# Three pairs of PSUM banks instead of two for the gate and up chains of a quantized FFN

## The edit

Chunk i takes the pair `PSW[0]`, `PSW[1]` or `PSW[3]` by i modulo 3, gate in the lower and up in the upper half, in place of the two pairs of `PSW[0]` and `PSW[1]`. The gate chain waits for the SiLU of chunk i-3, the up chain for the product of chunk i-3. The first three chunks wait for the sums of the stage before to leave their banks. The first two chains of the next stage, which write `PSW[3]`, now wait for the SiLU and the product of chunk 95, the last one. Number, shape and order of all instructions on all engines stay.

```diff
+        def gate_bank(i):
+            return PSW[(0, 1, 3)[i % 3]][:, 0:512]
+
+        def up_bank(i):
+            return PSW[(0, 1, 3)[i % 3]][:, 512:1024]
...
                     i = tt * 6 + c
-                    b = 2 * (i % 2)
                     e.wait_ge(ft_ld[c].at("ffn"))
-                    e.wait_ge(ac.at("ffn", "silu", i - 2) if i >= 2 else dv.at("mlp", "sum", 12 + (0, 1, 3)[i]))
-                    chain([PS[b][:, 0:w]], [XQT[tt % 2][:, ft * 128:ft * 128 + 128] for ft in range(FT)],
+                    e.wait_ge(ac.at("ffn", "silu", i - 3) if i >= 3 else dv.at("mlp", "sum", 12 + (0, 1, 3)[i]))
+                    chain([gate_bank(i)[:, 0:w]], [XQT[tt % 2][:, ft * 128:ft * 128 + 128] for ft in range(FT)],
                           [[gate_up(c, 0, ft)] for ft in range(FT)]).then_inc(*mm.inc("ffn", "g", i))
-                    if i >= 2:
-                        e.wait_ge(dv.at("ffn", "h", i - 2))
-                    chain([PS[b + 1][:, 0:w]], [XQT[tt % 2][:, ft * 128:ft * 128 + 128] for ft in range(FT)],
+                    if i >= 3:
+                        e.wait_ge(dv.at("ffn", "h", i - 3))
+                    chain([up_bank(i)[:, 0:w]], [XQT[tt % 2][:, ft * 128:ft * 128 + 128] for ft in range(FT)],
                           [[gate_up(c, 1, ft)] for ft in range(FT)]).then_inc(*mm.inc("ffn", "u", i))
...
                     elif i >= 2:
                         e.wait_ge(ac.at("flow", i - 2))
+                    else:
+                        e.wait_ge(dv.at("ffn", "h", 95) if i else ac.at("ffn", "silu", 95))
...
-                    h.activation(HB[tt % 2][c // 2][:, c % 2 * 512:c % 2 * 512 + w], PS[2 * (i % 2)][:, 0:w], AF.Silu
+                    h.activation(HB[tt % 2][c // 2][:, c % 2 * 512:c % 2 * 512 + w], gate_bank(i)[:, 0:w], AF.Silu
...
-                        h.tensor_tensor(hb, PS[2 * (i % 2) + 1][:, 0:cw], hb, op=ALU.mult).then_inc(*dv.inc("ffn", "h", i))
+                        h.tensor_tensor(hb, up_bank(i)[:, 0:cw], hb, op=ALU.mult).then_inc(*dv.inc("ffn", "h", i))
```

## What the kernel has to compute

```python
x = ln(x + L0_attn(x))          # linear attention and a GELU MLP
x = ln(x + L0_ffn(x))           # the stage of the change
x = ln(x + L1_attn(x))          # causal softmax attention
x = ln(x + L1_ffn(x))

def fp4_quant_dequant(x):       # blocks of 16 along the last dimension
    scale = max(max(abs(xb)) / 6, 1e-12)
    return GRID[searchsorted(MID, abs(xb / scale))] * sign(xb) * scale

def fp4_linear(x, w): return einsum('bsk,nk->bsn', q(x), q(w))   # q = fp4_quant_dequant

def L0_ffn(x):                  # x 2048 x 1024 per core, w_gate and w_up 2816 x 1024
    gate, y = fp4_linear(x, w_gate), fp4_linear(x, w_up)
    return fp4_linear(silu(gate) * y, w_down)                    # w_down 1024 x 2816
```

## Where the time went without the edit

| what | before |
|---|---|
| time, median of 3 | 2163.55 us |
| profiled execution | 2162.28 us |
| span of the profiled slowest core | 2160.7 us |
| TensorE busy | 1950.6 us (90%) |
| VectorE busy | 1358.8 us (63%) |
| ScalarE busy | 816.3 us (38%) |
| mean granted clock over the cores | 0.975 to 0.98 |

### One profiled run, no edit

How to read it: one execution, slowest core, us unless ns; L and a number is a source line. 1 busy time by engine, 2 the same in 40 slices (tenths; PEclk the granted TensorE clock), 3 DMA queues, 4 the chain that set the end, 5 groups by cost and what they waited for, 6 DMA issues and landing times.

```text
span 2160.7 us, 29892 instructions; the slowest of 8 cores (2141.7 to 2160.7 us)
## 1 busy us (share of the span) xinstructions
PE 1950.6 (90%) x10052; PEld 834.4 (39%) x10052; DVE 1358.8 (63%) x2291; ACT 816.3 (38%) x1151; POOL 433.2 (20%) x584
## 2 busy tenths in 40 slices
PE   4989898989999998979999999999989988988997
PEld 1333344444444444434444444443333332223443
DVE  2668755655564736388888888833643535666785
ACT  1563333571433324012122112225666667662111
POOL 5221233205241514200000000022212113220000
PEclk9999899999999999989999999999999999999999
DMA  9994469838575579772122222385000107103211
GB/s 142 166 168 91 87 135 187 150 72 245 136 223 161 182 189 198 192 127 41 34 47 56 42 44 57 64 129 93 1 1 11 50 1 133 35 29 75 83 49 69
DMA packets 286709, 215.62 MB, mean 100 GB/s; under 512 B 224992, under 2 KB 229344, under 8 KB 286048
## 3 DMA queue, kind: packets, MB, share of 16 engines
q1 hardware_dynamic: 245120, 110.93, 24.6%
q0 software_dynamic: 41440, 102.80, 23.3%
HBM read 177.50 MB, written 41.42 MB: 101 GB/s over the span
## 4 chain that ended last, share of the span: by engine, by line
PE 57%; DVE 19%; issue 7%; ACT 7%; DMA 6%; POOL 2%; SPq 1%; DVEq 1%; ACTq 0%; POOLq 0%
PE ps L350 30%; PE ps L467 9%; ACT BIG L808 4%; DVE BST L893 3%; PE ps L534 3%; PE ps L560 3%; PE ps L531 2%; PE ps L537 2%; PE ps L528 2%; PE ps L578 2%; DVE QSC L1090 2%; DVE QG L1082 2%; PE ps L585 1%; DMA ROT<-w_gate 1%; SPq L1474 1%
## 5 line engine op out<-in xcount | busy, mean ns | idle before, releaser
L350 PE MATMUL ps<-BIG 128*128 128x512 f16 x4608 | 1032.3, 384 | 110.5 <-DMA BIG<-Wq 28.1
L350 PEld LDWEIGHTS ps<-BIG 128*128 128x128 f16 x4608 | 449.6, 99 | 672.2 <-issue 190.3
L808 ACT ACTIVATE BIG<-ps 128x1024 f16<-128x1024 f32 (+1 forms) x320 | 269.4, 901 | 104.3 <-PE ps L560 104.1
L467 PE MATMUL ps<-BIG 128*128 128x512 f16 x1024 | 224.4, 381 | 8.1 <-ACT BIG L753 4.0
L350 PE MATMUL ps<-BIG,KVN 128*128 128x512 f16 (+1 forms) x768 | 159.9, 367 | 22.5 <-DVE bct L1140 21.3
L1420 POOL TENSOR_TENSOR BIG<-BIG,consts_b_s 128x256 f16<-128x256 f16 x128 | 87.7, 700 | 370.2 <-ACT BIG L808 369.6
L467 PEld LDWEIGHTS ps<-BIG 128*128 128x128 f16 x1024 | 100.0, 98 | 130.7 <-issue 13.8
L753 ACT ACTIVATE BIG<-ps,consts_f_s 128x512 f16<-128x512 f32 x128 | 86.5, 684 | 143.0 <-PE ps L350 142.6
L560 PE MATMUL ps<-BIG 64*128 64x512 f16 (+3 forms) x640 | 103.7, 351 | 33.0 <-ACT BIG L808 32.5
L1307 POOL TENSOR_TENSOR bct<-bct,QG 128x1024 f16<-128x1024 f16 (+1 forms) x57 | 106.7, 1872 | 97.9 <-DVE bct L878 97.5
L350 PEld LDWEIGHTS ps<-BIG,KVN 128*128 128x128 f16 x768 | 74.8, 99 | 108.1 <-issue 35.6
(11 more groups left out here) (206 smaller groups left out, 2364.8 us busy)
## 6 DMA issues: line engine op xcount, KB each, us to landing
BIG<-w2scr SPq DMA_DIRECT2D x128, 256.0 KB, 5.4
wgoA<-bct POOLq DMA_DIRECT2D x33, 256.0 KB, 5.0
w2scr<-W POOLq DMA_DIRECT2D x32, 256.0 KB, 7.3
BIG<-W POOLq DMA_DIRECT2D x32, 256.0 KB, 19.3
y<-BIG SPq DMA_DIRECT2D x16, 512.0 KB, 2.6
XST<-w_gate POOLq DMA_DIRECT2D x12, 512.0 KB, 9.9
BIG<-xT POOLq DMA_DIRECT2D x32, 128.0 KB, 23.4
ROT<-w_gate POOLq DMA_DIRECT2D x8, 512.0 KB, 11.8
```

Source lines behind the costliest of these rows:

```text
L350: last = h.matmul(bank, lhs[j], rhs[j][b], start=(j == 0), stop=(j == n - 1 and extra is None))
L467: last = h.matmul(DB[j][half], blk(G3, k2, 512, j * 128, j * 128 + 128), blk(WAB, k2 % 8, 1024, half * 512, half * 512 + 512), start=(k2 = ...
L808: h.activation(prob(n)[:, :, q0:512], PSW[n % 2][:, :].rearrange("p (h c) -> p h c", c=512)[:, :, q0:512], AF.Exp).then_inc(*ac.inc("attn" ...
```

## Forecast, written ahead of the run

TensorE and VectorE were taken to hold each other up in this stage; 15.4 us of VectorE's waits, 1.2 us for one more tile and 2.6 us for the last leg make 19 us, less about 1 us: 2146 us, range 2140 to 2156 us.

## On the chip

The edit saved 0.64% of the run time.

The kernel after the change takes 2147.56 us, the median of 6 runs, beside 2162.32 us before. The ratio is 0.9936 with a 95% interval of 0.9914 to 0.9957, that is 13.8 us less, between 9.3 and 18.6 us. Medians in this document cover all executions, also some in which one die ran at a lower clock; the ratios leave those out and are the numbers to go by.

The account below looks back on a forecast made before the run.

Parts of the forecast that it names:

- The size: Whole kernel: 2146 us, range 2140 to 2156 us; faster by over 0.3% given 0.90, within 0.3% 0.07, slower 0.03.
- VectorE's waits: VectorE before finish in this stage: 15.4 us of waiting in 13 tiles, 1.2 us each, would vanish.
- The period: Time per tile in this stage: from about 31 us to about 29.8 us, set by a never idle VectorE.
- TensorE's waits: TensorE's 38.9 us of waits in the stage shrink only by what VectorE saves, plus once 2.6 us.
- The last leg: End of the stage: 2.6 us gained once from the shorter last leg, plus 1.2 us for one tile behind the window.
- Behind the stage: Just after the stage: about 1 us lost waiting for the awk load; attention, bound by TensorE, keeps the gain.
- the strongest way to the other side: Attention: less idle TensorE gets a lower clock; 1% of 750 us leaves about 2158 us, 3% 2170 us; no own chance given.
- Who sets the pace: In the stage after the change: VectorE is never idle and sets the period; the down projection ends some 1.5 us early.
- the mechanism and its two legs: TensorE behind the third chunk's read: 68 matmuls and 13.14 us become 52 and about 10.5 us with a third pair.
- the extra tile: The one tile behind the profiled window: 1.2 us more of VectorE's wait saved.

## Looking back

### Why the prediction was right, and which of its terms were off

The main cause, stated outright: with two pairs, the up chain of chunk 4 (the fifth of a tile's six chunks) stood behind VectorE's reading of the third chunk, called the third product here, and TensorE needed 68 matmuls and 13.14 us from there to the end of the down projection. VectorE waits for that end before `finish`, its step that adds the down projection to the rows. With a third pair only 52 matmuls and 10.53 us are left, which is less than VectorE needs to get there, so VectorE's wait is gone and the tile takes 30.15 us in place of 30.99. Putting that single wait back, with all three pairs in place, gave 1.0012 of the time before (0.9961 to 1.0064) and a stage of 501.4 us, against 0.9936 (0.9914 to 0.9957) and 481.9 us for the change and 499.4 us before it: the whole gain hangs on it.

Point by point:

- **The size.** 2146 us was forecast, 17.6 us less than the 2163.55 us before; 2147.56 us was measured, and a ratio that means 13.8 us less (9.3 to 18.6). In the profiled execution the stage is 17.5 us shorter in the median of the cores. The interval of the whole time holds both numbers. The first 900 us, which the change does not touch, move the slowest core by about as much as the two differ: the cores reached the stage between 904.7 and 921.6 us before and between 898.1 and 924.2 us after, and the slowest core of the profiled execution came to it 3.7 us later (924.2 for 920.5 us). That this is why 13.8 us and not 17.5 were measured is not shown.
- **VectorE's waits.** They were put at 15.4 us, the sum of 13 idle times before finish. Measured, the stretch from the start of the stage to the thirteenth finish is 14.8 us shorter: 2.2 us up to the first finish (64.6 to 62.3 us), and 12.6 us in the 12 distances behind it (375.9 to 363.3 us). The sum of idle times overstates a little, as each holds 0.10 us that is left in the kernel after the change too.
- **The period.** 29.8 us was forecast and 30.1 us measured. The wait was taken as 1.2 us a tile, an average; the idle time was 0.95 us in most tiles, 0.85 us without the 0.10 us that stays, and 2.10 us in three. This step was off: the average mixed two kinds of tile.
- **The clock.** The forecast did not see that the lower clock was part of the gain. On the slowest core, two tiles before the change ran 1.4 us longer, 2.8 us of the 12.6; behind gaps of 2.36 and 2.37 us TensorE resumed and was then granted 1.2 GHz for some 3 us, which lengthened the leg that VectorE waited for. After the change the gaps are 0.31 and 0.99 us in a plain tile and the granted clock is 1.00 through the middle of the stage on all cores. The tiles of the longer kind came back when the up chain of chunk 4 was made to wait as before. The Trainium skill, page "TensorE: Matmul & The Clock Gate", section "What's actually happening", has the rule: "the default state is throttled, and activity releases the throttle". The trace agrees in part: in the middle of the stage 0.50 was granted only behind gaps of 2.01 us or more, and 1.00 again once TensorE had worked on, but most gaps of that length (85 of 104 on the eight cores) had no fall behind them. Whether the shorter gaps keep the clock up was not tried separately. A fall can now be hidden under VectorE's work, as one at the start of the stage is in the kernel after the change (TensorE, a window of it, and VectorE's first finish, core 3):

```profile
966.90 18.27 PE L356 MATMUL ps<-BIG 128*128 128x512 f16 x84 [4.84 <-DVE XST L1147]
```

```profile
968.30:969.30 1.00, 1.00 (x4) 0.30 (x2) 0.79 (x3) 0.00 (x0) 0.00 (x0) 0.50 1.03 188
```

```profile
986.57 1.29 DVE L1136 TENSOR_TENSOR ROT<-ps,BIG 128x512 f16<-128x512 f32 x2
```

Before the change the same gap of 4.84 us and the same lower clock left VectorE 2.10 us idle before its first finish, in place of 0.95 us in a plain tile.
- **TensorE's waits.** They were to shrink by what VectorE saves and by the shorter last leg, that is by the whole gain of the stage. The two large rows of its waits for VectorE fell by only 11.3 us, from 38.9 to 27.6 us, and the rest came in part from its busy time: 457.16 us in the stage before, 453.40 us after, for the same matmuls at a mean granted clock of 0.98 and 0.99 (window, its length, busy time and instructions of each engine, granted clock, DMA share, GB/s). The forecast had no such term.

```profile
920.50:1419.90 499.40, 457.16 (x2188) 213.99 (x2187) 425.82 (x654) 97.94 (x142) 4.25 (x8) 0.98 0.31 58
```

```profile
924.20:1406.20 482.00, 453.40 (x2187) 212.78 (x2186) 424.95 (x654) 97.68 (x142) 4.25 (x8) 0.99 0.31 60
```

- **The last leg.** 1.2 us for one more tile and 2.6 us for the shorter leg at the end were added. The 2.6 us came: from the third product of tile 14 on, TensorE runs without a wait to the end of the stage, 192 matmuls in 39.05 us in place of 208 in 41.65 us. The 1.2 us did not, since in just that stretch VectorE's wait is not on the path. This term was counted once too often.
- **Behind the stage.** 1 us was taken off for the weights of attention, which TensorE already waited for. No loss is to be seen: that wait was 2.7 us for one block before and 1.2 and 1.1 us for two blocks after, and the stretch to the first exponential is 52.6 us before and 52.0 us after. The rest of the run kept its time (685.7 and 685.2 us), so the loss by a lower clock in attention, put forward as the strongest way to the other side, did not come. Its sums were off as well: 1% and 3% of 750 us are 7.5 and 22.5 us, which makes 2154 and 2169 us, not 2158 and 2170.
- **Who sets the pace.** The claims that VectorE works without a pause after the change, that TensorE's leg then ends some 1.5 us early (1.9 us measured), and that TensorE's waits are then harmless, held. Leaving one VectorE operation out in two of three quantizations, 1.0 us a tile, moved nothing with two pairs (ratio 1.0021, 0.9977 to 1.0066; VectorE's idle time before finish 1.95 us for 0.95) and shortened the stage by 14.2 us with three. Splitting the six banks as two for gates and four for ups gave 0.9928 (0.9886 to 0.9971), the same as the change: the third gate bank was not needed, and a deeper ring of ups did not shorten the tile (30.13 us).

So the mechanism and its two legs were right. Two terms were mis-sized, in opposite directions: VectorE's waits and the extra tile were put at 16.6 us and measured 14.8 us, and 1 us was taken off for the weights, where none was lost. The two errors partly cancelled, which is luck: the forecast was 18 us and the stage came out 17.5 us shorter.

### What to carry to other kernels

When two engines alternate, count the work that stands between the last wait of one and the event that the other waits for; one more buffer pays where it moves a chain from behind that wait to before it, here 16 matmuls (2.6 us) out of a leg of 68 (13.1 us). The chain of waits shows such a leg as one piece with a count (68 matmuls), and the count tells which chains to move. Once the engine that looked less busy is never idle, further buffers only move the other's waits, and the next microsecond is to be found in its own operations, which before the change would have given nothing.

The Trainium skill, page "Perfetto Trace Analysis", section "Optimization Strategy", reads a gap that repeats on the engine which should be saturated as a sign that there may be too few buffers for the next tile. The trace agrees: TensorE, busy 28.84 us of 31.0, had one gap of about 2 us in every tile, and a third up bank took it apart. Such gaps are worth something only while the other engine waits too: TensorE still waits some 17.3 us between 1016 and 1370 us after the change, and with four up banks the tile took as long.

### What the runs showed of the hardware

- In the kernel before, TensorE had a gap of 2.01 to 2.37 us in every tile in the middle of the stage. Behind 19 of these 104 gaps, 2 or 3 on each core, it was granted 0.50 of the clock, about 1 us (0.8 to 1.3) after it had resumed and for some 3 us. Each such fall made the tile 1.4 us longer, as VectorE waits behind TensorE there. The length of the gap does not tell which: on cores 0 to 3 and 6 the falls came behind the gaps of 2.36 and 2.37 us (and three behind 2.01 or 2.02 us), on cores 4, 5 and 7 behind gaps of 2.01 and 2.02 us only. In the middle of the stage the kernel after, the one with two gate and four up banks and the one with three pairs and less VectorE work had gaps of at most 1.8 us and no fall. The gap was not varied by itself.
- In the run with two pairs and less VectorE work, cores 2 and 3 were granted 0.79 to 0.81 of the clock from 950 to 1075 us. The distance from finish to finish rose from 30.98 to 34.96 us there and the idle time before finish to 5.93 us: with two pairs a slower TensorE goes straight into the time. No run here shows what three pairs do at that clock.
- Within the profiled execution the cores came to the stage within 17 us of each other before and within 26 us after, while the length of the stage itself spread over 1.6 and 0.4 us. A difference of some 10 us in one stage is better read from that stage on all eight cores than from the span of the slowest.
